# Layer 0's projection by v in fp32, and layer 1's target scores turned from a column

### What is the reference?

```python
# layer 0
Q = x @ q; K = x @ k
A = einsum('bnd,bmd->bnm', Q, K) / sqrt(128)
A = exp(tanh(A / 8.0) * 8.0) * adj
out = (A / A.sum(-1)) @ x @ v
# layer 1
x_h = elu(x @ Wi + bi)
a_src = x_h @ We[:H, 0]
a_tgt = x_h @ We[H:, 0]
e = sigmoid(a_tgt[:, :, None] + a_src[:, None, :] + be[0]) * mask
agg = einsum('bij,bjh->bih', e, x_h)
self_part = x_h * e.sum(-1, keepdims=True)
recv = elu(concat([agg, self_part]) @ Wn + bn)
out = concat([recv, x_h]) @ Wm + bm
```

### What was edited?

- Layer 0: ScalarE copies the transposed x once more, as plain fp32, to H (stage x0). VectorE's rest `xT_lo` waits for that copy. In the stage "query" TensorE multiplies tiles of H by v in fp32, where it made three fp32r passes of split x by split v. v's split at setup goes.
- Layer 1: the weights of the gate projection get a 130th column, the target half of We, so each tile of `xw` also holds the target scores as a column. In "edges" four transposes of that column, read as if it were 128 wide, write the row of target scores in every partition of psB, where a fp32 product of a constant matrix with H made it. They wait for the copy "w" of all tiles, and no longer for "w_last" alone.

```diff
-COPIED = {"xv": 1, "w_last": 2, "w": 3, "x3": 4}
+COPIED = {"x0": 1, "xv": 2, "w_last": 3, "w": 4, "x3": 5}
 DS = 129
+DW = 130
...
-        tgt_rows = sb("tgt_rows", [P, P])
-        v_hi, v_lo = sb("v_hi", [P, D], F32R), sb("v_lo", [P, D], F32R)
-        Wn1s = sb("Wn1s", [P, DS])
+        Wn1s = sb("Wn1s", [P, DW])
...
             def stage_x0(s, r):                       # ScalarE
                 turn(s, r, "x0")
+                nc.scalar.copy(H[s][:, :], psA[s][:, :]).then_inc(copied[s], 1)
...
             def stage_gates(s, r):                    # ScalarE
                 act.wait_ge(product[s], PRODUCTS * r + PRODUCT["w_last"])
-                nc.scalar.copy(xw[s][:, TILES - 1, :], psB[s][:, 0:DS]).then_inc(copied[s], 1)
+                nc.scalar.copy(xw[s][:, TILES - 1, :], psB[s][:, 0:DW]).then_inc(copied[s], 1)
...
-            nc.vector.tensor_copy(Wn1s[:, D:DS], We_sb[:, 0:1])
-            split_const(v_hi[:, :], v_lo[:, :], v_sb[:, :])
+            nc.vector.tensor_copy(Wn1s[:, D:DW], We_sb[:, :])
...
-            nc.vector.tensor_scalar(tgt_rows[:, :], ones[:, :], We_sb[:, 1:2], None, ALU.mult)
...
             def stage_x0(s, r):                       # VectorE
-                turn(s, r, "x0")
+                dve.wait_ge(copied[s], COPIES * r + COPIED["x0"])
+                lo_part(xT_lo[s][:, :], psA[s][:, :], xT_hi[s][:, :]).then_inc(xT_lo_ready[s], 1)
...
             def stage_query(s, r):                    # TensorE
                 ...
                 for t in range(TILES):
-                    c = slice(t * P, (t + 1) * P)
-                    last = three_pass(psA[s][:, t * D:(t + 1) * D], xT_hi[s][:, c], xT_lo[s][:, c], v_hi[:, :], v_lo[:, :])
+                    last = nc.tensor.matmul(psA[s][:, t * D:(t + 1) * D], H[s][:, t * P:(t + 1) * P], v_sb[:, :],
+                                            start=True, stop=True)
                 last.then_inc(product[s], 1)
...
             def stage_gates(s, r):                    # TensorE
-                nc.tensor.matmul(psB[s][:, 0:DS], H[s][:, t * P:(t + 1) * P], Wn1s[:, :], start=True, stop=True).then_inc(product[s], 1)
+                nc.tensor.matmul(psB[s][:, 0:DW], H[s][:, t * P:(t + 1) * P], Wn1s[:, :], start=True, stop=True).then_inc(product[s], 1)
...
             def stage_edges(s, r):                    # TensorE
-                pe.wait_ge(copied[s], COPIES * r + COPIED["w_last"])
-                nc.tensor.matmul(psB[s][:, :], tgt_rows[:, :], H[s][:, :], start=True, stop=True).then_inc(product[s], 1)
+                pe.wait_ge(copied[s], COPIES * r + COPIED["w"])
+                transpose_tiles(psB[s], lambda t: xw[s][:, t, D + 1:D + 2].to_broadcast([P, P])).then_inc(product[s], 1)
```

More of the change, by code:

```diff
@@ L242, in build @@
         S = per_slot("S", [P, 2, N])
-        U = per_slot("U", [P, TILES * DS])
-        xw = [U[s][:, :].rearrange("p (t d) -> p t d", d=DS) for s in range(SLOTS)]
+        U = per_slot("U", [P, TILES * DW])
+        xw = [U[s][:, :].rearrange("p (t d) -> p t d", d=DW) for s in range(SLOTS)]
         H = per_slot("H", [P, N])
@@ L339, in w_tiles @@
         def w_tiles(ps):
-            return ps[:, 0:(TILES - 1) * DS].rearrange("p (t d) -> p t d", d=DS)
+            return ps[:, 0:(TILES - 1) * DW].rearrange("p (t d) -> p t d", d=DW)
         block = ctx.enter_context(nc.Block())
@@ L754, in stage_gates @@
                 dve.wait_ge(copied[s], COPIES * r + COPIED["w"])
-                nc.vector.tensor_scalar(src_bias[s][:, :].unsqueeze(2), xw[s][:, :, D:DS], be_sb[:, :], 0.5,
+                nc.vector.tensor_scalar(src_bias[s][:, :].unsqueeze(2), xw[s][:, :, D:D + 1], be_sb[:, :], 0.5,
                                         ALU.add, ALU.mult).then_inc(vector_done[s], 1)
```

### Where does the old version spend its time?

The page is one execution under the profiler, slowest core; times in us unless marked ns, Lnnn a source line. Parts: engine busy times, 40 slices in busy tenths (PEclk is TensorE's granted clock), DMA queues, the critical chain, the costliest instruction groups (busy, mean ns, idle before and its releaser), DMA issues.

```text
span 1982.0 us, 26575 instructions
## 1 busy us (share of the span) xinstructions
PE 1856.8 (94%) x9419; PEld 1433.0 (72%) x9419; DVE 1452.6 (73%) x3054; ACT 1355.7 (68%) x2689; POOL 925.5 (47%) x1009
## 2 busy tenths in 40 slices
PE   2999999999989999989998999989999999999997
PEld 2767777777767778677785877858777677776775
DVE  6787677766787667876778667786677876778666
ACT  0766678576775777667785767856768666686666
POOL 2354444444454443644536445363444544445444
PEclk6999999999999999999999999999999999999999
DMA  2000001000010000100000000100001000000000
GB/s 70 22 1 1 1 1 43 1 1 1 6 38 1 1 1 12 33 1 1 1 17 28 1 1 0 44 1 1 1 1 43 1 1 1 0 23 1 1 0 22
DMA packets 13479, 20.94 MB, mean 11 GB/s; under 512 B 2720, under 2 KB 5024, under 8 KB 13216
## 3 DMA queue, kind: packets, MB, share of 16 engines
q1 hardware_dynamic: 10768, 18.68, 2.8%
q10 hardware_dynamic: 2576, 0.53, 0.1%
HBM read 10.82 MB, written 8.39 MB: 10 GB/s over the span
## 4 chain that ended last, share of the span: by engine, by line
PE 68%; DVE 18%; ACT 7%; POOL 4%; issue 2%; DMA 0%; DVEq 0%; SPq 0%; ACTq 0%; POOLq 0%
PE psA L1067 7%; PE psA L1068 7%; PE psA L1099 6%; PE psB L896 5%; PE psB L897 5%; PE psB L898 5%; DVE E L762 4%; PE psA L891 4%; PE psA L896 3%; PE psA L897 3%; PE psA L898 3%; PE psA L967 3%; PE psB L967 3%; ACT X L480 2%; DVE U L745 2%
## 5 line engine op out<-in xcount | busy, mean ns | idle before, releaser
L439 POOL TENSOR_TENSOR S<-S,H 128x512 f32<-128x512 f32 x160 | 215.3, 1345 | 456.1 <-ACT S L582 456.1
L1067 PE MATMUL psA<-adjT_hi,nh_hi 128*128 128x512 f32 x640 | 269.3, 421 | 7.4 <-DVE nh_lo L688 6.7
L480 ACT ACTIVATE X<-X,shift,rstd 128x128 f32<-128x128 f32 x512 | 210.8, 492 | 81.4 <-POOL shift L410 80.5
L434 POOL TENSOR_TENSOR xT_lo<-H,xT_hi 128x512 fp32r<-128x512 f32 x160 | 219.9, 1391 | 82.4 <-ACT xT_hi L590 42.6
L1068 PE MATMUL psA<-adjT_hi,nh_lo 128*128 128x512 f32 x640 | 252.8, 395 | 0.0
L850 DVE SCALAR_TENSOR_TENSOR E<-E 128x512 f32<-128x512 f32 x160 | 182.3, 1139 | 85.0 <-ACT E L586 83.7
L405 POOL TENSOR_TENSOR neg_mean<-zero_cols,mv 128x4 f32<-128x4 f32 x128 | 39.9, 312 | 329.6 <-DVE mv L705 329.6
L845 DVE SCALAR_TENSOR_TENSOR E<-E,H 128x512 f32<-128x512 f32 x160 | 119.3, 750 | 85.5 <-ACT E L576 84.9
L576 ACT ACTIVATE E<-psB,r_bias 128x512 f32<-128x512 f32 x160 | 110.3, 689 | 89.3 <-PE psB L898 88.5
L1099 PE MATMUL psA<-E,u5T 128*128 128x512 f32 x320 | 164.4, 595 | 1.5 <-DVE E L845 1.5
L1067 PEld LDWEIGHTS psA<-adjT_hi,nh_hi 128*128 128x128 f32 x640 | 120.4, 188 | 45.1 <-DVE nh_lo L688 14.0
(11 more groups left out here) (228 smaller groups left out, 5306.0 us busy)
## 6 DMA issues: line engine op xcount, KB each, us to landing
xin<-in_x SPq DMA_DIRECT2D x32, 256.0 KB, 3.1
out<-X SPq DMA_DIRECT2D x32, 256.0 KB, 2.0
E<-in_adj SPq DMA_DIRECT2D x1, 1024.0 KB, 5.7
E<-in_L_gnn_w_w SPq DMA_DIRECT2D x3, 128.0 KB, 7.0
E<-in_L_gnn_weight SPq DMA_DIRECT2D x1, 192.0 KB, 6.1
E<-in_L_gnn_u_w SPq DMA_DIRECT2D x2, 64.0 KB, 6.5
Wm_sb<-in_L_gnn_Wm ACTq DMA_DIRECT2D x1, 128.0 KB, 6.3
E<-in_L_gnn_q SPq DMA_DIRECT2D x1, 64.0 KB, 5.5
```

The costliest lines, as they stand in the source:

```text
L434: nc.gpsimd.tensor_tensor(xT_lo[s][:, :], H[s][:, :], xT_hi[s][:, :].bitcast(F32), ALU.subtract).then_inc(pool_done[s], 1)
L439: nc.gpsimd.tensor_tensor(kept[s], kept[s], H[s][:, :], ALU.mult).then_inc(pool_done[s], 1)
L480: last = nc.scalar.activation(X[s][:, t, :], X[s][:, t, :], ACT.Identity, scale=rstd[s][:, t:t + 1], bias=shift[s][:, t:t + 1])
L1067: nc.tensor.matmul(psA[s][:, :], hi, adjT_hi[:, m, :], start=(m == 0), stop=False)
```

### How long did it take before?

| | |
|---|---|
| median of 3 runs | 1984.14 us (1983.68 to 1985.13) |
| the profiled execution, its span | 1982.0 us |
| PE busy | 1856.8 us, 94% |
| PEld busy | 1433.0 us, 72% |
| DVE busy | 1452.6 us, 73% |
| ACT busy | 1355.7 us, 68% |
| POOL busy | 925.5 us, 47% |
| the chain that ended last | PE 68%, DVE 18%, ACT 7%, POOL 4% |
| TensorE's granted clock | 0.9 or more of full speed in all slices but the first |

### What happened to the run time?

Run time stayed within half a per cent, down by 0.37%.

The changed kernel took 1978.11 us (median of 5 runs, 1976.99 to 1978.25) against 1984.74 us for the kernel before (5 runs, 1983.68 to 1986.52). The ratio is 0.9963, with a 95% interval of 0.9953 to 0.9974: 6.6 us, or 0.37%, faster, and the whole interval lies beyond 0.2%.

A forecast was written before the change was run, and what follows sets the result against it. The prediction took TensorE, with ScalarE close behind and feeding it, to bound layer 0, and VectorE layer 1. About 4 us kept in layer 0 and under 1 us of setup gave 1984.1 - 4.5 = 1979.6 us, range 1969 to 1989 us.

The forecast's parts named there:

- The price of the product: Layer 0, x by v on TensorE: 1.29 us falls to 0.90, freeing 0.4 us for each of 32 batch elements, 12 us in all.
- Most of it not kept: Layer 0: 16 us of added ScalarE copies turn much of TensorE's freed 12 us into waiting; a third, about 4 us, is kept.
- Layer 1 counted as nothing: Layer 1's target scores: 0.5 us less each on TensorE, start 0.4 us later, same end; VectorE bounds there, so no gain counted.
- a shorter setup: Setup before the rounds: counted as a gain of under 1 us.
- The feared way to the other side: Later target scores (0.4 us) and added copy (0.5 us) push the chain 1 us in each of 8 rounds: 1992 us; slower 0.18.

### Why was the prediction right, and where it was off?

The main cause: in layer 0 the product of x by v got shorter on TensorE (0.81 us for a batch element in place of 1.29), ScalarE's gaps of waiting for TensorE's scores closed, and the mix, the product of the exponentials with x by v, started 0.5 us earlier in each round; in rounds 1 to 7 that is 3.6 us of the 6.6. It is shown from several sides. With layer 0 alone changed the kernel took 1979.8 us against 1985.3 us before, with layer 1 alone changed 1985.3 us. One copy more a round on ScalarE, with TensorE's work left alone, gave the 0.5 us a round back (1982.7 us in all). Halving TensorE's records for the product once more gave nothing further in a round (20.50 us from the first transpose of x to the mix, against 20.48).

Point by point:

- The price of the product. The prediction put the twelve old records at 1.29 us and the eight new at 0.90 us by the pace of another fp32 product, 0.4 us less for a batch element, 12 us in all. The eight took 0.81 us, so 0.48 us less, 15 us in all. Records of 128 columns, each with its own weight load, follow each other here at 1.29/12 = 108 ns in three passes, 0.81/8 = 101 ns in fp32, 1.79/16 = 112 ns in the mix and 0.39/4 = 98 ns in a single fp32r pass. At this width a product costs by the number of its records, and two records of fp32 replaced three of fp32r. The Trainium skill, in "TensorE: Matmul & The Clock Gate", section "LDWEIGHTS (loading the stationary operand)", puts a load of 128 columns at 128/1.2, or 107 ns. The pace in the trace lies near that, within 10%; the record of one load is longer, 192 ns (median) for these products, and overlaps its neighbours.
- Most of it not kept. The prediction said that ScalarE, with 4.67 us idle in the 40 us of layer 0 and 16 us of copies to take in all, would hold back the mix, and kept a third, 4 us. Measured in rounds 1 to 7: 3.6 us of the 13.4 us that 28 batch elements were freed of (0.48 us each). Of the 1.9 us a round, 0.5 us reached the end and the rest became idle time of TensorE. That ScalarE holds back the mix is borne out, but it accounts for 0.49 us of the loss, the new wait before the mix. The larger part, about 0.85 us, was lost ahead of ScalarE's unbroken stretch, behind the products of the first two batch elements of a round, where TensorE comes to wait for VectorE's last steps of the round before; the prediction did not name this wait. So the third that it kept was a guess from totals, and that it came out so near was partly luck. The size follows from the rows: on ScalarE 0.88 us of gaps less one copy of 0.47 us, plus 0.15 us by which that stretch began sooner, less 0.06 us behind it, is 0.50 us.
- Layer 1 counted as nothing. The prediction had the target product (layer 1's target scores, now turned from a column by four transposes) start 0.4 us later, end where it ended, and the tanh wait for the source bias anyway. From the start of the copy to the tanh it was 1.43 us before and 1.39 us after, and alone this half moved nothing. The old product began 0.20 us behind the start of that copy, the transposes begin 0.59 us behind it: 0.4 us later, as forecast. The four transposes took 0.65 us with their tail, forecast 0.6. The Trainium skill, in "TensorE: Matmul & The Clock Gate", section "Part 4: PE-mode transpose", has a 128x128 transpose of bf16 at about 275 ns in one kernel. The trace has 273 ns as the length of one such record, in fp32, but in a row each starts 0.11 us behind the one before, so it is the distance of the starts that prices them.
- The term that was off: the start. The sum gave under 1 us to a shorter setup, and 4.5 us in all, where 6.6 us were measured. In the traces the first mix of all came at 61.80 us before and 60.17 us after, 1.6 us sooner: 0.3 us before the first transpose, and 1.3 us between it and the first mix (23.27 against 21.95 us), more than twice what a later round gains. Part of the 1.3 us goes with the clock: it rose to full 10.9 us after the round's first transpose before, and 10.0 us after. Two kernels with the same layer 0 product as the one before, in which it rose after 15.9 us, took 25.59 us (only layer 1 changed) and 25.89 us (only the copy added) there, some 0.5 us more for each microsecond at the lower clock. By that, as an estimate, 0.4 us of the 1.3 us are the earlier rise. Why it rose earlier is open, and neither of those two kernels was measurably slower in the whole.
- The rest of the 5.7 us by which the two spans differ, about 0.5 us, lies in stages that were not changed and moves with the short drops of the clock described below. It is not put down to the change. That the spans differ by 5.7 us and the medians by 6.6 is mostly the spread from run to run: the execution traced before took 1984.14 us against a median of 1984.74.

The feared way to the other side, in which the later target scores and the added copy both push the chain for 1 us a round, did not come: layer 1's half was measured alone at 1985.3 us and the copy alone at 1986.1 us, and for both the interval of the ratio to before includes 1. It was not far off in kind, though: in the changed kernel one copy more a round cost its full length, 0.52 us.

### What carries over to other kernels?

When two engines feed each other in a stretch, price a saving on one by the gaps that it closes on the other, and not by the time it frees: list the other engine's instructions there and compare the steps from start to start with the step back to back. An added instruction is free as long as such gaps hold it (the copy alone, 1986.1 us against 1985.2), and costs its full length from the first one on that they don't (one more a round, 0.52 us a round). Look at the ends of the stretch too: what is freed ahead of a wait for something else, here for VectorE's last sum of the round before, is lost there whatever the second engine does. Products of 128 columns with a weight load each cost by the number of records here (twelve 1.29 us, eight 0.81 us, four 0.39 us), so the two records of an fp32 product beat three passes of fp32r.

### What else the runs showed

- The added copy was free in the kernel before and so near the edge in the new one that removing it gained 0.05 us a round and doubling it in one slot lost 0.52 us.
- The first round varies between traces by more than the change of it. The traces with clock records at the start show the granted clock at the lower of its two levels (1.2 of 2.4 GHz, 0.5 in the rows) from some 15 us on, while TensorE was mostly idle in the setup, and well into the first products. Windows before, and then of the kernel with x by v in one pass:

```profile
0.00:38.00 38.00, 5.78 (x27) 5.19 (x27) 28.26 (x46) 0.00 (x0) 14.03 (x17) 0.70 0.31 92
38.00:52.00 14.00, 11.48 (x52) 10.32 (x53) 3.27 (x5) 6.19 (x10) 0.00 (x0) 0.59 0.00 1
```

```profile
38.00:52.00 14.00, 11.15 (x38) 9.13 (x39) 3.27 (x5) 8.60 (x15) 0.00 (x0) 0.50 0.00 1
```

  In the first the clock rose some 2.5 us before the window's end, in the second at its end: 14 us at the mean of 0.59 are 8.3 us at full clock, at 0.50 they are 7.0 us. The changed kernel's trace has no clock record ahead of 48.2 us, but its pace agrees with a rise there: the records of 512 columns at 47.06 and 47.49 us take 0.43 us each to the next start, and from 49.61 us on such records take 0.23 us. Over all eight traces round 0's layer 0 time mostly goes with this moment, counted from its first transpose: 20.37 us where the clock rose after 7.3 us (the change without the copy), 21.81 after 8.6, 21.93 after 9.9, 21.95 after 10.0, 23.27 after 10.9 (before), 23.01 after 14.0, 25.59 and 25.89 after 15.9.
- Behind the first round the clock drops to 0.5 now and then for a short while, in other rounds in each trace. Ahead of the one shown (612.6 us) TensorE had been busy for 6.0 of 8 us, with its 1.8 us of waiting at the end of layer 1 among them. Windows of the end of layer 1 and the start of layer 2 in round 2, before and then after:

```profile
612.00:640.00 28.00, 27.44 (x189) 26.85 (x190) 19.50 (x55) 16.22 (x50) 7.94 (x11) 0.94 0.00 1
```

```profile
609.20:637.20 28.00, 26.92 (x194) 25.70 (x195) 20.39 (x60) 16.42 (x51) 8.68 (x15) 1.00 0.01 1
```

  Over this stretch the lead of the changed kernel grew from 2.9 to 3.8 us, in stages that are the same in both; two rounds later, with a drop in the changed kernel's trace, it lost 0.9 us. Differences under 1 us in one trace are not to be read as the change's, unless all rounds show them.
